# Splitting every second down projection into three float32r matmuls, with the operands prepared on ScalarE and GpSimd

### What does this kernel compute?

```python
# x: (4, 512, 128), ctx: (4, 77, 128), all float32
x = x + attention(layernorm(x), ctx, ctx) @ W_out.T + b_out
h = layernorm(x)
shared = gelu(h @ shared_up) @ shared_down            # 2 shared experts of 64 units
probs = softmax(h @ router_w.T)                       # 16 routed experts of 64 units
gate = the 4 largest probs of each token, else 0
routed = (gelu(h @ routed_up) * gate) @ routed_down
x = x + shared + routed
```

### Which lines change?

For the chunks 10, 12, 14, 16, 19, 21, 23, 25, 28, 30 and 32 the down projection is no longer one float32 matmul but three float32r ones: high weights times high input, low weights times high input, high weights times low input. ScalarE rounds the gated chunk to its high part, two chunks behind the chunk whose GELU it has just done, and GpSimd subtracts the high part from the gated chunk to get the low one, in slots between its standard deviations. Four buffers hold each part. The down weights are rounded once by ScalarE (after chunk 5) and their low part is made by GpSimd in three pieces.

```diff
@@ -25,6 +25,10 @@
 
 
 LAG = 5
+N_SPLIT = 4
+HIGH_AFTER = 2
+LOW_AFTER = 2
+DOWN_HIGH = 5
 OUT_AFTER = 3
 
 LOW_PARTS = 3
@@ -49,6 +53,7 @@
 GATET = (11, 19, 28)
 
 GATED = [g for g in range(N_CHUNKS) if g % C]
+SPLIT_DOWN = [g for g in range(C, N_CHUNKS - 2) if g % C % 2]
 
 
 def stage_batch(g, slots):
@@ -117,6 +122,8 @@
         up_hi = sb("up_hi", [P, C, P], f32r)
         up_lo = sb("up_lo", [P, C, P], f32r)
         down_f = sb("down_f", [P, C, D])
+        down_hi = sb("down_hi", [P, C, D], f32r)
+        down_lo = sb("down_lo", [P, C, D], f32r)
         kc = sb("kc", [P, B * KEYS])
         vproj = sb("vproj", [KEYS, B, D])
         mhalf = sb("mhalf", [P, J])
@@ -152,6 +159,8 @@
         gate_wide = sb("gate_wide", [P, B, J, P])
         act_r = sb("act_r", [P, N_ACT, S])
         gated_r = sb("gated_r", [P, N_GATED, S])
+        hi_r = sb("hi_r", [P, N_SPLIT, S], f32r)
+        lo_r = sb("lo_r", [P, N_SPLIT, S], f32r)
         ffnT = sb("ffnT", [P, 2, S])
 
 
@@ -199,6 +208,8 @@
         esum_ready, resum_ready, chosen_ready, gnum_ready, gate_ready = map(sem, (
             "esum_ready", "resum_ready", "chosen_ready", "gnum_ready", "gate_ready"))
         gates_spread = sem("gates_spread")
+        downhi_ready, downlo_ready, hi_chunks, lo_chunks = map(sem, (
+            "downhi_ready", "downlo_ready", "hi_chunks", "lo_chunks"))
         up_chunks, act_chunks, gated_chunks, down_chunks = map(sem, (
             "up_chunks", "act_chunks", "gated_chunks", "down_chunks"))
         ffnT_ready, outT_done, out_ready, stored = map(sem, ("ffnT_ready", "outT_done", "out_ready", "stored"))
@@ -274,6 +285,23 @@
                     nc.gpsimd.tensor_tensor(up_lo[:, part, :], up_f[:, part, :], up_hi[:, part, :].bitcast(f32),
                                             ALU.subtract).then_inc(uplo_ready, 1)
 
+            def down_low():
+
+                pool.wait_ge(downhi_ready, 1)
+                for c in range(0, C, LOW_PARTS):
+                    part = slice(c, c + LOW_PARTS)
+                    nc.gpsimd.tensor_tensor(down_lo[:, part, :], down_f[:, part, :], down_hi[:, part, :].bitcast(f32),
+                                            ALU.subtract).then_inc(downlo_ready, 1)
+
+            def low(g):
+
+                n = SPLIT_DOWN.index(g)
+                pool.wait_ge(hi_chunks, n + 1)
+                if n >= N_SPLIT:
+                    wait_source_free(pool, SPLIT_DOWN[n - N_SPLIT])
+                nc.gpsimd.tensor_tensor(lo_r[:, n % N_SPLIT, :], source(g), hi_r[:, n % N_SPLIT, :].bitcast(f32),
+                                        ALU.subtract).then_inc(lo_chunks, 1)
+
             rstd1(0)
             rstd2(0)
             rstd1(1)
@@ -282,9 +310,14 @@
             up_low()
             rstd2(1)
             rstd1(2)
-            rstd1(3)
-            rstd2(2)
-            rstd2(3)
+            down_low()
+            for g in range(C, N_CHUNKS):
+                if g == STATS1[2]:
+                    rstd1(3)
+                if (b := stage_batch(g, STATS)) is not None:
+                    rstd2(b)
+                if g - LOW_AFTER in SPLIT_DOWN:
+                    low(g - LOW_AFTER)
 
 
         @block.scalar
@@ -324,6 +357,14 @@
             def router_exp(b):
                 act.wait_ge(dlog_ready, b + 1)
                 nc.scalar.activation(expl[:, b, :, :], dlog[:, b, :, 0:N_ROUTED], ACT.Exp).then_inc(expl_ready, 1)
+
+            def high(g):
+
+                n = SPLIT_DOWN.index(g)
+                act.wait_ge(gated_chunks, GATED.index(g) + 1)
+                if n >= N_SPLIT:
+                    wait_source_free(act, SPLIT_DOWN[n - N_SPLIT])
+                nc.scalar.copy(hi_r[:, n % N_SPLIT, :], source(g)).then_inc(hi_chunks, 1)
 
             def copy_ffnT(b):
                 act.wait_ge(down_chunks, C * (b + 1))
@@ -362,6 +403,11 @@
                         else:
                             wait_source_free(act, g - N_ACT)
                     nc.scalar.activation(act_r[:, g % N_ACT, :], up_bank[g][:, :], ACT.Gelu).then_inc(act_chunks, 1)
+                if g == DOWN_HIGH:
+                    act.wait_ge(ld_down, 16)
+                    nc.scalar.copy(down_hi[:, :, :], down_f[:, :, :]).then_inc(downhi_ready, 1)
+                if g - HIGH_AFTER in SPLIT_DOWN:
+                    high(g - HIGH_AFTER)
                 if (b := finished_batch(g, 0)) is not None:
                     copy_ffnT(b)
 
@@ -668,8 +714,18 @@
                 if c == 0 and b:
                     pe.wait_ge(ffnT_ready, b)
                 first, last = c == 0, c == C - 1
-                wait_source(pe, g)
-                mm = nc.tensor.matmul(down_ps[:, :], down_f[:, c, :], source(g), start=first, stop=last)
+                if g in SPLIT_DOWN:
+                    n = SPLIT_DOWN.index(g)
+                    if n == 0:
+                        pe.wait_ge(downlo_ready, C // LOW_PARTS)
+                    pe.wait_ge(lo_chunks, n + 1)
+                    hi, lo = hi_r[:, n % N_SPLIT, :], lo_r[:, n % N_SPLIT, :]
+                    nc.tensor.matmul(down_ps[:, :], down_hi[:, c, :], hi, start=False, stop=False)
+                    nc.tensor.matmul(down_ps[:, :], down_lo[:, c, :], hi, start=False, stop=False)
+                    mm = nc.tensor.matmul(down_ps[:, :], down_hi[:, c, :], lo, start=False, stop=last)
+                else:
+                    wait_source(pe, g)
+                    mm = nc.tensor.matmul(down_ps[:, :], down_f[:, c, :], source(g), start=first, stop=last)
                 mm.then_inc(down_chunks, 1)
 
             def transpose_out(b):
```

### Where does the old version spend its time?

How to read it: one execution, slowest core, us unless ns; L and a number is a source line. 1 busy time by engine, 2 the same in 40 slices (tenths; PEclk the granted TensorE clock), 3 DMA queues, 4 the chain that set the end, 5 groups by cost and what they waited for, 6 DMA issues and landing times.

```text
span 94.0 us, 1289 instructions
## 1 busy us (share of the span) xinstructions
PE 85.7 (91%) x390; PEld 56.0 (60%) x390; DVE 61.0 (65%) x237; ACT 45.4 (48%) x80; POOL 14.5 (15%) x32
## 2 busy tenths in 40 slices
PE   5599968998999995999999999999999999999950
PEld 5497956566445561786576577746856655574410
DVE  0326798855989957789589766987986353445020
ACT  5005703693738886204546995274099436322020
POOL 3070065166224000053100000050000000000000
PEclk9999999999999999999999999999999999999998
DMA  2989910000000000000000020000002000002003
GB/s 63 311 282 405 415 71 7 3 0 0 0 0 0 0 0 0 0 7 0 0 3 3 0 102 10 0 0 0 7 0 112 0 0 0 0 0 112 0 0 112
DMA packets 1878, 4.76 MB, mean 51 GB/s; under 512 B 208, under 2 KB 464, under 8 KB 1872
## 3 DMA queue, kind: packets, MB, share of 16 engines
q1 hardware_dynamic: 1872, 4.69, 13.7%
HBM read 3.64 MB, written 1.05 MB: 50 GB/s over the span
## 4 chain that ended last, share of the span: by engine, by line
PE 67%; DVE 16%; ACT 7%; DMA 3%; issue 2%; POOL 1%; DVEq 0%; ACTq 0%
PE down L672 28%; PE up L663 4%; PE up L661 4%; PE up L662 4%; PE bank_c L606 4%; DVE gated_r L546 3%; DMA first_sb<-first_dram 3%; PE bank_b L622 3%; DVE bn L374 3%; ACT L364 3%; DVE x L414 3%; PE down L689 2%; PE bank_a L663 2%; PE bank_a L661 2%; PE bank_a L662 2%
## 5 line engine op out<-in xcount | busy, mean ns | idle before, releaser
L672 PE MATMUL down<-gated_r,down_f 128*128 128x512 f32 x64 | 31.8, 591 | 0.0
L546 DVE TENSOR_TENSOR gated_r<-act_r,gb 128x512 f32<-128x512 f32 x32 | 21.5, 680 | 13.0 <-ACT act_r L364 11.0
L364 ACT ACTIVATE act_r<-up 128x512 f32<-128x512 f32 x24 | 14.4, 599 | 14.7 <-PE up L663 13.6
L672 PEld LDWEIGHTS down<-gated_r,down_f 128*128 128x128 f32 x64 | 12.1, 189 | 5.9 <-issue 3.6
L661 PE MATMUL up<-xn_hi,up_hi 128*128 128x512 f32 x18 | 12.1, 672 | 0.0
L364 ACT ACTIVATE act_r<-bank_a 128x512 f32<-128x512 f32 x12 | 7.2, 596 | 9.6 <-PE bank_a L663 6.8
L258 POOL TENSOR_TENSOR rs<-var,mhalf 128x4 f32<-128x4 f32 (+1 forms) x10 | 8.9, 887 | 0.8
L255 POOL TENSOR_SCALAR var<-mv 128x4 f32<-128x4 f32 (+1 forms) x10 | 2.0, 196 | 44.3 <-DVE mv L380 44.2
L663 PE MATMUL up<-xn_hi,up_lo 128*128 128x512 f32 x18 | 7.1, 396 | 0.0
L662 PE MATMUL up<-xn_lo,up_hi 128*128 128x512 f32 x18 | 7.1, 392 | 0.0
L654 PE MATMUL up<-xn_f,up_f 128*128 128x512 f32 x12 | 6.1, 603 | 0.0
(11 more groups left out here) (96 smaller groups left out, 133.1 us busy)
## 6 DMA issues: line engine op xcount, KB each, us to landing
pair_sb<-pairs_dram SPq DMA_DIRECT2D x3, 512.0 KB, 7.8
out_dram<-x SPq DMA_DIRECT2D x3, 256.0 KB, 2.0
up_f<-upT_dram SPq DMA_DIRECT2D x1, 576.0 KB, 7.0
down_f<-downT_dram SPq DMA_DIRECT2D x1, 576.0 KB, 8.8
aux_sb<-aux_dram SPq DMA_DIRECT2D x1, 315.5 KB, 4.1
first_sb<-first_dram SPq DMA_DIRECT2D x1, 294.5 KB, 3.0
xT_sb<-xT_dram SPq DMA_DIRECT2D x1, 256.0 KB, 3.1
out_dram<-x SPq DMA_DIRECT2D x2, 128.0 KB, 1.8
```

The costliest lines, as they stand in the source:

```text
L364: nc.scalar.activation(act_r[:, g % N_ACT, :], up_bank[g][:, :], ACT.Gelu).then_inc(act_chunks, 1)
L546: nc.vector.tensor_tensor(gated_r[:, r % N_GATED, :], act_r[:, g % N_ACT, :], gb_ps[g // C % 2][:, :], ALU.mult).then_inc(gated_chunks, 1)
L672: mm = nc.tensor.matmul(down_ps[:, :], down_f[:, c, :], source(g), start=first, stop=last)
```

### How fast was the old version?

| | |
|---|---|
| time, median of 3 (lowest to highest) | 96.6 us (95.94 to 98.55) |
| the profiled execution's own time | 95.83 us |
| its span in the trace | 94.0 us |
| TensorE busy (PE) | 85.7 us, 91% |
| VectorE busy (DVE) | 61.0 us, 65% |
| ScalarE busy (ACT) | 45.4 us, 48% |
| GpSimd busy (POOL) | 14.5 us, 15% |
| chain that ended last | PE 67%, DVE 16%, ACT 7% |

### What did the forecast say?

The prediction took TensorE alone to bound the kernel from about 38 to 90 us: 1.7 us gained there less 0.3 us lost to ScalarE's order, 1.4 us off about 96.5, gave 95.1 us, range 94.1 to 96.8 us.

### What happened to the run time?

The edit cost 6.5% of the run time.

| | before | after |
|---|---|---|
| time, median (lowest to highest) | 96.27 us (95.65 to 98.55) | 103.7 us (101.97 to 106.5) |
| ratio of the undisturbed runs, 95% interval | | 1.0645 (1.0498 to 1.0793) |
| the profiled execution: time, span | 95.83, 94.0 us | 101.97, 99.8 us |
| PE, DVE, ACT, POOL busy | 85.7, 61.0, 45.4, 14.5 us | 86.6, 67.5, 51.6, 32.0 us |
| chain that ended last: PE, DVE, ACT | 67%, 16%, 7% | 41%, 27%, 15% |

Two of the four executions after (104.84 and 106.5 us) ran at a mean granted clock of 0.95 and 0.935 and are left out of the ratio; the two it rests on took 101.97 and 102.56 us. The kernel is slower by 6 us.

A forecast was written before the change was run, and what follows sets the result against it.

The forecast's parts named there:

- Step 1: TensorE's chain, about 38 to 90 us: eleven split projections at 0.70 instead of 0.86 us take 1.7 us off.
- Step 2: GpSimd, mostly idle, subtracts a chunk in 1.33 us, about one and a half chunks ahead; TensorE does not wait.
- an idle stretch of 9 us: On GpSimd: the time in which the 3 us of subtractions for the weights' low part were to fall.
- The prediction's way to slower: Copies delay batches 2, 3; subtractions over 2 us hold projections 0.4 us each: 99 us (slower by over 2%: 0.08).
- Step 3: ScalarE, batch 3: chunk 23's copy ahead of table load and router's exponential makes gates 0.57 us later, 0.3 us lost.
- just fit: Batch 2: the same ScalarE delays, to softmax and the probabilities' copy, were to cost no time.

### Why was the prediction wrong?

The forecast was 95.1 us, 1.4 us faster; the kernel became 6.45% slower (5.0 to 7.9%), some 6 us.

**The main cause.** GpSimd's subtractions, off the path themselves, hold up VectorE's instructions that are on it. After GpSimd has computed batch 2's and batch 3's standard deviations it starts two subtractions of 1.26 to 1.28 us each at once, 0.06 us ahead of the four normalisations that wait for the same standard deviations, and these take 3.09 and 3.01 us instead of 1.1. With the eleven subtractions left out and everything else of the change kept, the kernel took 96.9 us (ratio to before 1.013) instead of about 102 (1.0645). With all the work kept and GpSimd only made to wait until the normalisations are done, it took 98.2 us (1.0242).

**Step 1, TensorE's gain: right.** The forecast took 0.70 us for three float32r matmuls against 0.86 us for a float32 one, eleven times, all on the path: 1.7 us. The rows after show 0.70 us, and with only the matmuls of the change the ratio was 0.9825, 1.7 us.

**Step 2, GpSimd has room: this step failed.** It priced a subtraction at 1.33 us (1.28 measured) and said that GpSimd was mostly idle and TensorE would not wait for its results. Both are true: TensorE waited 0.3 us for a low part, once. But it looked only at who needs GpSimd's result, and not at what VectorE does in the same microsecond. Two losses come from here. The two normalisations cost 1.9 us each. The weights' low part, put into "an idle stretch of 9 us", lay beside VectorE's bias product (0.77 instead of 0.16 us) and input subtraction (1.36 instead of 0.69), on the chain of batch 1: 1.28 us. With only seven of the eleven chunks split (not 10, 12, 19 and 21), putting this work behind those two instructions moved the ratio from 1.0186 to 1.0046, 1.3 us. The router's comparison was held too, 0.98 and 0.72 instead of 0.22 us in batches 2 and 3, but that cost nothing: VectorE's next instruction waited for ScalarE's exponentials, which ended later still. The prediction's way to slower had subtractions of over 2 us that TensorE waits for; the subtractions kept their length, and it was VectorE that grew.

Which instructions are held is seen in the same trace: the comparison, the bias product and the input's subtraction (two inputs in SBUF) and the normalisation (one SBUF input, SBUF output) are; the gating multiplication (680 ns in both kernels) and the final sum (0.68 us beside a subtraction), with one input in PSUM, are not. The Trainium skill states this in "SBUF — State Buffer", section "Who interferes with whom": VectorE's second port pair is GpSimd's only one, taken as an exclusive lock by a `tensor_scalar` in a 2-port mode and, for reading, by an instruction with two SBUF inputs, and whoever issues first keeps it for the whole instruction. This trace agrees for the first subtraction of each batch: it started 0.06 us earlier, and the first normalisation ended only behind it. The second subtraction and the second normalisation of batch 2 start within 0.02 us of each other, too close to tell the order; there too it was VectorE that was held. In that section's terms the gating multiplication needs the dedicated pair alone, which its unchanged 680 ns bear out.

**Step 3, ScalarE's order costs 0.3 us in batch 3 and nothing in batch 2: right in kind and too small, as it missed a path in batch 2.** The kernel with the eleven subtractions left out isolates it. In batch 3 the rounding ahead of the table load cost 0.5 us: the gate transposes started 0.23 us later than TensorE alone would have reached them, near the forecast, and then took 0.66 us of the chain behind an idle TensorE, where before they followed a matmul without a gap and took 0.44 us. In batch 2, where the delays were said to "just fit", two roundings of 0.51 us add up on one chain (GELU, rounding, table load, softmax, table load, two GELUs, rounding, copy of the probabilities, gating, attention output, normalisation) and cost 1.1 us. The forecast named the delays only as far as the copy of the probabilities; the GELU behind that copy, whose gated result stands on VectorE ahead of the attention's output, it did not follow. Together 1.6 us, nearly the whole gain of 1.7. With only the seven chunks split and the weights' low part moved, so that what GpSimd held lay off the chain, the kernel took 95.95 us, ratio 1.0046: the roundings used up what the split projections gave.

**A consequence that the forecast did not have: the clock.** Held by the slow normalisation of batch 3, TensorE was busy 0.65 us of the 3 us up to 69 us, and its granted clock fell from 1.0 to 0.5 (2.4 to 1.2 GHz) from 68.8 to 72.2 us. The chain's three transposes took 0.99 us, against 0.84 us behind batch 2's held normalisation at full clock, and six matmuls 2.5 instead of 1.4: 1.2 us. The Trainium skill, "TensorE: Matmul & The Clock Gate", section "What's actually happening", has the clock released by activity and gated without it; here the two levels and the idle stretch ahead agree with it. The fall does not follow from a held normalisation alone: with the roundings left out, batch 3's normalisations took the same 3.02 us and the clock stayed at 1.0, but there TensorE was busy 1.47 us of the 3 us ahead of the transposes. The scatter of the changed kernel (mean clock 0.983, 0.982, 0.95 and 0.935 in its four runs) fits this; it was not tested apart.

**The sum,** from the chains of before and after: +0.96 us up to the gate transposes of batch 1 (1.28 us of the weights' low part, less 0.31 us by which this execution was earlier in batch 0), +1.9 us at batch 2's normalisation, +2.6 us up to the end of batch 3's transposes (a second normalisation, ScalarE's 1.1 us and 0.2 us of low clock, less 0.6 us for the split projections), +1.2 us up to the end of batch 3's gate transposes (1.0 us of low clock and the rounding, less 0.3 us), and -0.8 us behind them, where five split projections run undisturbed: +5.8 us at the last copy (95.80 against 90.03 us). The terms also account for the kernel with the eleven subtractions left out: 1.3 us for the weights' low part and 1.6 us for ScalarE, less 1.7 us, are 1.2 us, and its ratio of 1.013 is 1.2 us of 96.

### What carries over to other kernels?

Work given to an idle GpSimd has to be checked against VectorE's timeline: a VectorE instruction on the critical chain with two inputs in SBUF, or one like the normalisation here (a tensor and scalars, from SBUF to SBUF), can be held until the GpSimd instruction beside it ends, however short it is itself (here 0.16 to 0.69 us), while those with a PSUM input run on. The worst slot found here is right behind a GpSimd result that VectorE waits for, since both start in the same moment. One wait in GpSimd's queue moved it, and a long GpSimd instruction is better placed beside VectorE's PSUM work. A held instruction costs only what its chain has no room for: the comparison, held by up to 0.9 us, cost nothing. And a gain of 0.16 us per chunk on TensorE does not carry a 0.5 us instruction on an engine whose table loads, softmax and copies are themselves a chain.

### What did the runs show of the hardware?

- A GpSimd subtraction of 128x512 float32 (1.28 us) made a 0.22 us comparison of VectorE take up to 1.13 us and four normalisations of 1.1 us together 3.1 us, while a 0.68 us sum with one PSUM input beside it stayed at 0.68 us.
- The holding goes both ways: the weights' three subtractions took 1229 ns each beside VectorE's SBUF work, and 2.94 us for all three, 0.98 each, when they ran after it.
- TensorE ran at half its clock for 3.4 us behind a stretch in which it worked 0.65 of 3 us.
